# Loads one pair ahead, a new order on three queues, and norms spread by a step-0 column, in a linear-attention and ternary-FFN kernel

### Which function is being tuned?

```python
xn = x * rsqrt(mean(x * x) + eps)                 # x: 4096 tokens x 512
q, k, v = (silu(xn @ W.T) for W in (Wq, Wk, Wv))
g = sigmoid(xn @ Wg.T)
# chunks of 64 tokens, one after the other; kv: 512 x 512, starts at 0
s = (qt @ kt.T) * tril
ot = s @ vt + qt @ kv
kv = kv + kt.T @ vt
x = layernorm(x + (o * g) @ Wp.T)
# ternary(W) = clip(round(W / scale), -1, 1) * scale, scale = mean(|W|) + 1e-8
x = layernorm(x + (silu(x @ ternary(W_up).T) * (x @ ternary(W_gate).T)) @ ternary(W_down).T)
```

### What was edited?

Norms: before, GpSimd multiplied the identity by each of the two norms (two 128x128 diagonals per pair), and TensorE multiplied a matrix of ones by both in one matmul of 256 columns. After, TensorE takes the norm column with step 0 as the 128x128 weights and the identity as moving data, one matmul of 128 columns per chunk, without diagonals. The own four chunks are done likewise, without the diagonals of VectorE.

Loads: the x rows are issued one pair further ahead, the own rows and own x earlier. FFN pieces: the sums are dealt out so that no pair sums two pieces of the streaming slot. ScalarE squares the rows before it splits x, squares the own rows and splits the own x inside the last pair; VectorE takes the own x low parts earlier, and the low parts of the output weights and the FFN scales later. GpSimd computes the first norms between the combinations of the weights. The last output chunk is divided 384 and 128 instead of 256 and 256, the last norm subtracts and multiplies in one operation, and the epsilon is added on VectorE. Declarations, semaphores and small consequences are left out below.

```diff
@@ -43,7 +43,7 @@
 
-LAST_HALVES = [slice(0, D // 2), slice(D // 2, D)]
+LAST_PARTS = [slice(0, D - P), slice(D - P, D)]
 
...
@@ -134,8 +134,8 @@
          + [(t, STREAM + 1 + t % 2) for t in range(2 * PER_MAT, PIECES)])
-SUMS = {0: [0, 1, 16], 1: [2, 3, 4], 2: [5, 6, 7], 3: [17], 4: [8, 9], 5: [10, 11], 6: [14, 15], 7: [12, 13], 8: [18, 19],
-        9: [20, 21], 10: [22], 11: [23]}
+SUMS = {0: [0, 1, 2, 16], 1: [3, 4, 17], 2: [5, 6, 7], 3: [18], 4: [8, 9], 5: [10, 11], 6: [14, 15, 19], 7: [12, 13], 8: [20],
+        9: [21], 10: [22], 11: [23]}
 CODES = {3: [0, 1], 4: [2, 3], 5: [4, 5], 6: [6, 7], 8: [12, 13], 9: [10, 11], 10: [14, 15], 11: [8, 9]}
...
@@ -443,23 +441,25 @@
             load_piece(n)
-        sp.wait_ge(wlo_ready, 2 * KT)
+        load_rows(4)
+        load_x(2)
+        load_rows(5)
+        sp.wait_ge(bank_full, len(EARLY))
+        load_piece(STREAM)
         sp.wait_ge(traw_ready, 4)
         for n in range(RESIDENT + 2, RESIDENT + 4):
             load_piece(n)
-        sp.wait_ge(bank_full, len(EARLY))
-        load_piece(STREAM)
         for q in range(PAIRS):
-            if q + 2 < PAIRS:
+            if 0 < q and q + 3 < PAIRS:
+                load_rows(q + 5)
+            if 0 < q and q + 2 < PAIRS:
                 load_x(q + 2)
-                load_rows(q + 4)
             if q == PAIRS - 2:
+                sp.wait_ge(xlo_ready, 2 * (PAIRS - 1))
+                sp.dma_start(rows_own[:], x_own_rows).then_inc(rows_own_loaded, 16)
                 sp.wait_ge(ssq_ready, PREFIX)
                 for n in range(2):
                     load_late(XO + n)
-            if q == PAIRS - 1:
-                sp.wait_ge(xlo_ready, 2 * (PAIRS - 1))
-                sp.dma_start(rows_own[:], x_own_rows).then_inc(rows_own_loaded, 16)
             for n in loads_at(q):
...
@@ -540,15 +540,18 @@
 
-            pe.wait_ge(norms_ready, 2 * q)
+            pe.wait_ge(norm_ready, q)
+            pe.wait_ge(ident_ready, 1)
             if q == 1:
                 pe.wait_ge(bank_read, ORDER_ROWS["pv", FIRST])
             elif q == 2:
                 pe.wait_ge(bank_read, ORDER_ROWS["pv", FIRST + 1])
             else:
                 pe.wait_ge(quarter_silu, quarter(q - 2, V_A))
-            pe.matmul(norm_bank(q)[:, 0:2 * P], ones_r[:], norms_diagonal[:].rearrange("p c t -> p (c t)"), start=True, stop=True,
-                      skip_group_check=True).then_inc(norms_spread, 1)
+            for n, c in enumerate(chunks_of(q)):
+                mm = pe.matmul(norm_bank(q)[:, n * P:(n + 1) * P], norm[:, c:c + 1].broadcast_to((P, P)), ident_r[:], start=n == 0,
+                               stop=True, skip_group_check=True)
+            mm.then_inc(norms_spread, 1)
 
...
@@ -667,11 +670,11 @@
 
-        pe.wait_ge(diagonal_ready, TT)
+        pe.wait_ge(rms_own_ready, 1)
         free_bank(("n", 0))
         for t in range(TT):
-            mm = pe.matmul(bank(("n", 0))[:, t * P:(t + 1) * P], ones[:], diagonals[:, t, :], start=t == 0, stop=True,
-                           skip_group_check=True)
+            mm = pe.matmul(bank(("n", 0))[:, t * P:(t + 1) * P], rms_own[:, t:t + 1].broadcast_to((P, P)), ident[:], start=t == 0,
+                           stop=True, skip_group_check=True)
         mm.then_inc(row_spread, 1)
...
@@ -897,11 +900,13 @@
             act.wait_ge(abs_done, summed(t) - 1)
+            if summed(t) == PIECES:
+                act.wait_ge(ssq_own_ready, TT)
             act.activation(magnitudes[:], slot_of_piece(LOADS[first_load(t)][1]), ACT.Abs, accum_out=asum[:, t:t + 1]).then_inc(abs_done, 1)
 
         def square_own(t):
             act.wait_ge(rows_own_loaded, 16)
-            act.wait_ge(abs_done, PIECES)
+            act.wait_ge(abs_done, PIECES - 1)
             act.wait_ge(ssq_own_ready, t)
...
@@ -939,33 +946,32 @@
             high_of(q, K_A)
+            if q + 2 < PAIRS:
+                square_x(q + 2)
             if q + 1 < PAIRS:
                 split_x(q + 1)
+            else:
+                for t in range(TT // 2):
+                    square_own(t)
             keep(q, "P6", of_p6)
             if q + 1 < PAIRS:
                 split_combined(q + 1)
-            if q + 2 < PAIRS:
-                square_x(q + 2)
-            if q == PAIRS - 1:
-                for t in SUMS[q]:
-                    sum_piece(t)
+            else:
+                for t in range(TT // 2, TT):
+                    square_own(t)
+                act.wait_ge(ssq_own_ready, TT)
+                split_late(XO)
             keep(q, "P5", of_p1_p5)
-            if q < PAIRS - 1:
-                sum_piece(SUMS[q][0])
+            for t in SUMS[q][:1]:
+                sum_piece(t)
             silu_of(q, V_B)
             high_of(q, V_B)
+            for t in SUMS[q][1:]:
+                sum_piece(t)
             if q == PAIRS - 1:
-                for t in range(TT):
-                    square_own(t)
-                act.wait_ge(ssq_own_ready, TT)
-            else:
-                for t in SUMS[q][1:]:
-                    sum_piece(t)
+                split_late(XO + 1)
             silu_of(q, V_A)
             high_of(q, V_A)
-            if q == PAIRS - 1:
-                for n in range(2):
-                    split_late(XO + n)
         silu_of(PAIRS - 1, K_B)
...
@@ -1202,21 +1206,19 @@
                 low_combined(q + 1)
+            if q == PAIRS - 1:
+                low_late(XO)
             for t in CODES.get(q, [])[1:]:
                 code_piece(t)
             low_part(quarters(q)[V_B])
             for m in SUMMED_IN:
                 if SUMMED_IN[m] == q:
                     sum_of_mat(m)
-        for n in range(2):
-            low_late(XO + n)
-        dve.wait_ge(consts_ready, 3)
-        dve.wait_ge(rms_own_ready, 1)
-        for t in range(TT):
-            dve.tensor_scalar(diagonals[:, t, :], ident[:], rms_own[:, t:t + 1], None, ALU.mult).then_inc(diagonal_ready, 1)
+        low_late(XO + 1)
         add_up(PAIRS - 1, K_B)
         low_part(quarters(PAIRS - 1)[V_A])
         low_part(quarters(PAIRS - 1)[K_B])
+        dve.wait_ge(abs_done, PIECES)
         dve.wait_ge(row_spread, 1)
...
@@ -1246,15 +1248,14 @@
                 code_piece(LATE_CODES[m + 5])
-        ffn_scales()
-        for n in range(2):
-            low_late(WP + n)
-
         for t in range(KT):
             dve.wait_ge(kvhi_ready, t + 1)
             dve.tensor_tensor(kv[:, 1, t, :], state[t][:], kv[:, 0, t, :].bitcast(F32), ALU.subtract).then_inc(kvlo_ready, 1)
         for j in range(TT):
             low_part(("s", j))
+        for n in range(2):
+            low_late(WP + n)
+        ffn_scales()
         for m in range(KT):
...
@@ -1315,17 +1316,20 @@
             dve.wait_ge(mean2_ready, tt + 1)
-            dve.tensor_scalar(y32[:, tt, :], y32[:, tt, :], ln2[:, tt, 0:1], None, ALU.subtract).then_inc(centred, 1)
+            dve.tensor_scalar(ln2[:, tt, 1:2], ln2[:, tt, 1:2], LN_EPS, None, ALU.add).then_inc(var2_ready, 1)
+            if cols.stop < D:
+                left = y32[:, tt, cols.stop:D]
+                dve.tensor_scalar(left, left, ln2[:, tt, 0:1], None, ALU.subtract).then_inc(centred, 1)
             dve.wait_ge(rstd2_ready, tt + 1)
-            dve.wait_ge(centred, tt + 1)
-            dve.tensor_scalar(y32[:, tt, cols], y32[:, tt, cols], rstd2[:, tt:tt + 1], None, ALU.mult).then_inc(out_ready, 1)
+            dve.tensor_scalar(y32[:, tt, cols], y32[:, tt, cols], ln2[:, tt, 0:1], rstd2[:, tt:tt + 1], ALU.subtract,
+                              ALU.mult).then_inc(out_ready, 1)
 
         for tt in range(TT - 1):
             add_ffn(tt, work[tt][:], tt, slice(0, D))
             norm_out(tt, 1, slice(0, D))
-        for n, half in enumerate(LAST_HALVES):
-            add_ffn(TT - 1 + n, LAST_BANKS[n][:, 0:D // 2], TT - 1, half)
-        norm_out(TT - 1, len(LAST_HALVES), LAST_HALVES[0])
+        for n, half in enumerate(LAST_PARTS):
+            add_ffn(TT - 1 + n, LAST_BANKS[n][:, 0:half.stop - half.start], TT - 1, half)
+        norm_out(TT - 1, len(LAST_PARTS), LAST_PARTS[0])
 
...
@@ -1369,18 +1358,31 @@
             pool.wait_ge(norm_ready, q)
-            if q > 1:
-                pool.wait_ge(norms_spread, q - 1)
-            for n, c in enumerate(chunks_of(q)):
-                pool.tensor_scalar(norms_diagonal[:, n, :], ident[:], norm[:, c:c + 1].bitcast(F32), None, ALU.mult).then_inc(norms_ready, 1)
             pool.tensor_tensor(rest[:, cols], norm[:, cols].bitcast(F32), minus_one[:], ALU.pow).then_inc(inverse_ready, 1)
             pool.wait_ge(inverse_ready, q)
             pool.tensor_tensor(rest[:, cols], rest[:, cols], rms[:, cols], ALU.mult).then_inc(rest_ready, 1)
 
+        def combine_weights():
+
+            top, bottom = ([raw_vk[:, 2 * n:2 * n + 2, which, :] for which in (K_, V_)] for n in range(2))
+            pool.wait_ge(wlo_ready, 2 * KT)
+            t1, t2, t3, t4 = (t_raw[:, n] for n in range(4))
```

(54 more changed lines are left out.)

### What does the profiler show before the change?

How to read it: one execution, slowest core, us unless ns; L and a number is a source line. 1 busy time by engine, 2 the same in 40 slices (tenths; PEclk the granted TensorE clock), 3 DMA queues, 4 the chain that set the end, 5 groups by cost and what they waited for, 6 DMA issues and landing times.

```text
span 425.1 us, 5207 instructions; the slowest of 8 cores (415.5 to 425.1 us)
## 1 busy us (share of the span) xinstructions
PE 398.6 (94%) x1891; PEld 304.5 (72%) x1891; DVE 262.1 (62%) x381; ACT 223.6 (53%) x387; POOL 87.7 (21%) x122
## 2 busy tenths in 40 slices
PE   8998799999997999959999399999899999999994
PEld 7886688888786888848788288888688864444454
DVE  3478873778785884937785545887732642333473
ACT  4594859886767777737655545443511442223300
POOL 1099713305325223123200100000000400000021
PEclk9999699999998999979999699999899999999998
DMA  8999253305573502151530260325000000000011
GB/s 197 303 264 292 81 150 99 101 0 139 159 212 111 221 1 100 49 213 42 191 148 1 80 219 0 103 96 197 2 0 2 0 2 2 1 0 2 0 51 49
DMA packets 12410, 41.24 MB, mean 97 GB/s; under 512 B 1376, under 2 KB 1632, under 8 KB 12256
## 3 DMA queue, kind: packets, MB, share of 16 engines
q1 hardware_dynamic: 12384, 40.90, 30.5%
HBM read 39.85 MB, written 1.05 MB: 96 GB/s over the span
## 4 chain that ended last, share of the span: by engine, by line
PE 54%; DMA 7%; DVE 7%; ACT 4%; issue 3%; SPq 1%; POOLq 0%; POOL 0%; ACTq 0%
PE work L491 21%; PE state L491 13%; PE state L733 13%; PE work L740 6%; DMA rows<-x_rows 4%; DVE codes L1146 2%; DMA stage_s<-w_ffn 2%; DVE below L1144 1%; DMA stage_c<-w_ffn 1%; PE state L740 1%; ACT t L847 1%; ACT magnitudes L906 1%; DVE x_odd L1107 1%; PE work L706 1%; DVE kv L1255 1%
## 5 line engine op out<-in xcount | busy, mean ns | idle before, releaser
L491 PE MATMUL state<-kv_parts 128*128 128x512 f32 x336 | 84.9, 398 | 1.4 <-DVE kv_parts L1063 1.4
L491 PEld LDWEIGHTS state<-kv_parts 128*128 128x128 f32 x336 | 63.9, 193 | 15.5 <-DVE kv_parts L1063 2.0
L1063 DVE TENSOR_TENSOR kv_parts<-t,kv_parts 128x512 fp32r<-128x512 f32 x56 | 49.3, 890 | 27.7 <-ACT kv_parts L854 24.1
L733 PE MATMUL state<-yT,codes 128*128 128x512 f16 (+1 forms) x352 | 57.4, 321 | 0.0
L733 PEld LDWEIGHTS state<-yT,codes 128*128 128x128 fp8e4 x352 | 29.2, 98 | 26.3
L1397 POOL TENSOR_SCALAR ln<-ln 128x1 f32<-128x1 f32 x8 | 3.0, 372 | 164.9 <-DVE ln L1274 85.0
L847 ACT ACTIVATE t<-t,rest 128x512 f32<-128x512 f32 x33 | 23.7, 719 | 24.3 <-DVE t L1122 24.3
L491 PE MATMUL work<-w_t,x_odd 128*128 128x512 f32 x144 | 36.4, 395 | 0.0
L491 PE MATMUL work<-w_kv,x_even 128*128 128x512 f32 x138 | 35.8, 410 | 0.2 <-ACT of_p_p L865 0.2
L491 PEld LDWEIGHTS work<-w_kv,x_even 128*128 128x128 f32 x138 | 27.4, 200 | 6.5 <-ACT of_p_p L865 0.7
L491 PEld LDWEIGHTS work<-w_t,x_odd 128*128 128x128 f32 x144 | 27.7, 193 | 6.0
(11 more groups left out here) (159 smaller groups left out, 676.3 us busy)
## 6 DMA issues: line engine op xcount, KB each, us to landing
rows<-x_rows SPq DMA_DIRECT2D x14, 512.0 KB, 6.0
x_raw<-x_pairs SPq DMA_DIRECT2D x12, 512.0 KB, 5.8
stage_r<-w_ffn SPq DMA_DIRECT2D x10, 512.0 KB, 7.3
stage_e<-w_ffn SPq DMA_DIRECT2D x8, 512.0 KB, 4.5
stage_s<-w_ffn SPq DMA_DIRECT2D x8, 512.0 KB, 3.8
stage_c<-w_ffn SPq DMA_DIRECT2D x8, 512.0 KB, 3.9
late<-w_late SPq DMA_DIRECT2D x6, 512.0 KB, 5.2
raw_vk<-w_vk SPq DMA_DIRECT2D x8, 256.0 KB, 7.8
```

What stands on the lines that cost most here:

```text
L491: mm = pe.matmul(dst, lhs(a), rhs(b), start=start and n == 0, stop=stop and n == 2, skip_group_check=True)
L733: mm = pe.matmul(dst[:, cols], codes[:, which * ET + t, k * P:(k + 1) * P], yT[:, part, k, cols], start=part == 0 and k == 0, stop=part == ...
L1063: dve.tensor_tensor(parts_of(use, 1), slot32(use)[:, 0:cols], parts_of(use, 0).bitcast(F32), ALU.subtract).then_inc(lo_ready, 1)
```

### How fast was the old version?

| | us |
|---|---|
| time, median of 3 | 428.12 (425.41 to 428.43) |
| profiled execution, time | 426.94 |
| its span on the slowest core (core 5) | 425.1 |
| spans of the eight cores | 415.5 to 425.1 |
| TensorE busy in the span | 398.6 |
| ScalarE, VectorE, GpSimd busy | 223.6, 262.1, 87.7 |

### What was predicted before the run?

TensorE, busy nearly throughout, sets the end; 16.4 us of waits and 5.9 us of low clock, plus 1.5 us, less 4 us, gave 19.8 us. With other small waits the forecast was 407.5 us, range 400 to 415.

### Did it help?

The edit saved 6.0% of the run time.

| | before | after |
|---|---|---|
| time, median, us | 428.08 (425.41 to 428.43) | 402.5 (401.03 to 402.78) |
| profiled execution: time, its span, us | 426.94, 425.1 (core 5) | 402.21, 400.5 (core 0) |
| TensorE, ScalarE, VectorE, GpSimd busy, us | 398.6, 223.6, 262.1, 87.7 | 390.5, 221.5, 259.0, 75.2 |

The ratio is 0.9404, with an interval of 0.935 to 0.9457: 25.6 us off the median. The forecast was 407.5 us, 400 to 415. In some executions a die runs at a lower granted clock, whatever the kernel: one of the four behind the median of after took 422.57 us so, and the range and the ratio leave it out; three of the five of the kernel with the last pair as before, further down, carry such a clock into its median of 449.59 us.

What follows compares the result with a forecast made beforehand.

Steps and rivals of the forecast that it cites:

- The streamed sums: TensorE's 3.5 us wait behind ScalarE's silu comes of its 6.19 us wait for one pair's second streamed piece; it goes.
- The end of the prefix: TensorE's 6.8 us wait shrinks; about 2 us stay for the own x's second half, with 0.5 us of low clock.
- Low clock: Slow TensorE clock after three waits, 5.9 us, and an estimated 1.5 us behind late rows, counted as gain.
- The start: TensorE's 3.6 us wait for first norm diagonals goes; the first pair's wait for weights' low parts may keep 0.5 us.
- The norm spread: Two matmuls for one on TensorE, 11 times, an estimated 0.1 us each, costing 1 us.
- The tail: Gain below a microsecond, the shorter norm chain being partly paid by the narrow matmuls; counted as nothing.
- The late rows: TensorE's 2.5 us wait for the kept product comes of rows landing late; it goes with rows loaded a pair further ahead.
- the strongest way to the other side: Squares ahead of split in ScalarE's queue: late rows cost all 11 pairs 25 us, giving 433 us; chance of slower 0.02.

### Why was the prediction right, and where its sizes were off?

**Main cause.** TensorE does the same work; it waits less and runs less time at half its clock. Its idle time fell from 26.5 to 10.0 us, and the loss to a low clock, added up window by window, from 9.95 to 1.5 us. Together 25.0 us, against 24.6 us between the spans. What took the waits away is the order of loads and of queues, as runs with one part undone show. They are compared by the mean span of cores 2 and 3, where the kernel after has 397.6 us and the kernel before 418.9 to 419.5. With the sums of the FFN pieces alone dealt out as before it was 406.6 us (9.0 us more), with the last pair alone as before 404.2 us (6.6 us), with GpSimd's start alone as before 399.7 us (2.1 us), and with the loads of rows and x alone as before 420.1 us (22.5 us, the whole gain). The step-0 spread, put alone into the kernel before, brought 1.7 us of 418.9. These parts add up to far more than the 21.3 us gained on these cores, mainly because the loads are a condition of the other parts, as told below. The time fell by more, 25.6 us, since it goes by the slowest core, and before the change that core lost the most to a low clock and to late rows.

**The streamed sums: mechanism right, price too low.** The prediction said that ScalarE's wait for a second piece in one slot kept TensorE from its norm spread, for 3.5 us. With the old sums put back, ScalarE waited 6.20 us for that load again, and TensorE 3.5 us. But in the same two pairs TensorE also waited for low parts, 1.4 us in the trace of before; the prediction left that wait out. In the kernel before:

```profile
PE state L491 <- DVE kv_parts L1063: 1.4, 2, 0.7
```

With its low clock the undone part cost 9.0 us, where the prediction had 3.5 us of waiting and 1.7 us of clock. And the shared slot is not the whole of ScalarE's wait: in the run with the old sums the load left 3.2 us after the slot was free, because SyncE's queue held another load ahead of it. What an earlier issue would have brought was not measured.

**The end of the prefix: a mis-sized term.** The prediction kept 2 us of waiting and 0.5 us of low clock there, since half of the own x is still split after the last sum. The trace of after has 0.7 us and the clock at 1.00 from 215 to 220 us. With the last pair put back as before, but without diagonals, TensorE waited 2.6 us for the own norms and 2.2 us for the own x.

**Low clock: right in kind, low in size.** Counted were 5.9 us from three windows and 1.5 us estimated; 8.5 us went. Window by window, the late-row stretch lost 1.5 us as estimated (2.5 us busy at 0.50, 1.13 us at 0.88, 2.5 us at 0.94), and the stretch behind the silu 2.5 us, where one wide window at 0.83 had given 1.7: it left out the busy time between 187.5 and 190 us at 0.50. In the kernel before:

```profile
187.50:190.00 2.50, 1.71 (x4) 1.25 (x5) 0.98 (x2) 2.18 (x4) 0.00 (x0) 0.50 0.79 275
```

(The columns are start and end, length, the busy times of TensorE, its weight loads, VectorE, ScalarE and GpSimd, the granted clock, and DMA.) The Trainium skill, page "TensorE: Matmul & The Clock Gate", section "HAM oscillation — how this bites in real kernels", puts the penalty at the throttled duration times (1 - 1.2/2.4). The trace of before agrees within 0.3 us: twelve matmuls of 512 columns took 5.16 us at 45.12 us, at 0.50, and twelve like them 2.89 us at 55.55 us, at 1.00, so that the half clock cost 2.3 us, where half of 5.16 is 2.6.

**The start.** The first norms' wait of 3.6 us went, and 0.6 us for the first split x came up, near the 0.5 us that the prediction kept for the first pair. With GpSimd's start alone put back as before, less came back than the trace of before suggests, 2.1 us: the diagonals stayed out, the wait was only 1.7 us on core 2 and 2.3 us on core 3, and low clock followed on core 3 alone (1.5 us).

**The norm spread.** One steady pair took 163.47 - 148.36 = 15.11 us before and 139.31 - 124.10 = 15.21 us after, 0.1 us more, 11 times: the 1 us that was counted. It is paid in other pairs too: from the second on, all the spreads follow each other at 15.21 or 15.22 us in the kernel after.

**The tail: the prediction counted nothing, 0.6 us came.** It set the narrow matmuls against the shorter chain. But 32 matmuls of 128 columns took 1.95 us and 32 of 256 took 3.66 us, 61 and 114 ns each or 0.48 and 0.45 ns per column, so the narrow ones cost next to nothing, and the chain from the last sum to the store went from 2.86 to 2.29 us. The Trainium skill, page "TensorE: Matmul & The Clock Gate", section "Wait — 56ns, not 53.3ns?", has 55.6 ns for back-to-back matmuls of 128 columns; the 61 ns here, which hold the end of the last one, agree within 10%.

**The late rows, and the strongest way to the other side.** The prediction said that TensorE's waits for the kept product come of rows that land late. The trace of before shows the chain: ScalarE waits for the rows, squares them, copies the kept product at 130.74 us, and TensorE goes on at 131.37.

```profile
129.50 0.63 ACT L872 ACTIVATE rows<-rows 128x512 f32<-128x512 f32 x1 [3.82 <-DMA rows<-x_rows]
```

With the new loads alone, on the kernel before, this wait was gone on all eight cores, and the gain was 1.0 us. The prediction also named the danger: squares ahead of the split of x turn late rows into waits in the pairs, up to 433 us. The mechanism is real and didn't happen, since the loads stand far enough ahead. With the loads of rows and x alone as before, ScalarE waited for rows in nine places, TensorE five times for the kept product (11.8 us on core 3) and once for the split x (5.4 us), and the kernel took 428.3 us beside 431.29 us for before on the same chip: the whole gain gone. With the squares too put back it was 404.3 us on cores 2 and 3 in place of 420.1: 15.8 of the 22.5 us are late rows in front of the moved squares. The other 6.7 us lie for the most part in the first pair, where TensorE waited 4.8 and 3.7 us for the split x, with 1.4 and 1.5 us of low clock. There the old load order issues the rows only after GpSimd's weight combinations, and these end later with the first norms between them (39.51 us against 33.97 before). So the earlier rows are hardly a gain by themselves; they are what the new order on ScalarE and on GpSimd needs.

**The sum.** 16.4 us of waits and 1.4 that were left out, 8.5 us of clock, 0.6 us at the tail, less 0.7 at the end of the prefix, 0.6 at the first split and 1.1 for the spread give 24.5 us; the spans of the slowest cores differ by 24.6, and so close an agreement is partly luck, as these are two different cores. The prediction had 19.8 us in its sum and 20.6 us in its forecast, 5.0 us under the 25.6 of the median. The range held the time.

What stays open: how much the new place of the squares gains in the pairs by itself. In no run was it taken back with the new loads kept. Of the tail's three changes none was undone alone either.

### What carries over to other kernels?

A reorder in an in-order queue and the loads that feed it are one change: with rows a pair ahead the whole change was worth 21.3 us, and with the old loads nothing, while 14.6 us stayed when the squares went back with the loads. Look for this also where an engine only releases a load: moving GpSimd's norms up held back the rows that SyncE issues behind GpSimd. Where two streamed pieces share a slot, two uses of it in one stage put a whole load onto the queue. When a wait is priced, add the low clock behind it from narrow windows, and every smaller wait that hangs on the same late instruction.

### What was not expected of the hardware?

The same kernel's wait of nearly the same length was followed by a low clock on one core and not on another. In the kernel after, core 0 waited 2.2 us for kv and then ran at 0.79 and 0.53; when the same kernel was run again, core 2 waited 2.3 us at the same point, and its windows are (columns as above):

```profile
275.00:277.50 2.50, 0.50 (x5) 0.35 (x4) 2.28 (x4) 2.14 (x5) 0.00 (x0) 1.00 0.00 0
277.50:280.00 2.50, 2.24 (x10) 1.85 (x11) 1.30 (x4) 1.48 (x4) 0.00 (x0) 1.00 0.00 0
```

It is so within one execution too. In that of the kernel after, core 7 waited 2.0 us for kv and kept its clock (first line), and core 2 waited 1.8 us and did not (second line, after that 0.60):

```profile
277.50:280.00 2.50, 1.77 (x8) 1.47 (x9) 1.77 (x5) 1.12 (x3) 0.00 (x0) 1.00 0.00 0
277.50:280.00 2.50, 2.50 (x9) 1.96 (x9) 1.35 (x3) 1.70 (x4) 0.00 (x0) 0.72 0.00 0
```

In the kernel before, cores 3 and 7 both waited 2.8 us for the first norms; core 3 stayed at 1.00, core 7 fell to 0.74 and 0.58. So in these runs low clock behind a wait of 2 to 3 us was a chance, not a fixed price, and a sum that counts it in full on every core counts too much. The low parts of the output weights and the FFN scales were moved behind kv for this very wait. On the cores that ended last it was 2.1 us before and is 2.2 us after; over the eight cores it was 1.1 to 2.1 us (mean 1.7) and is 0.2 to 2.2 us (mean 1.2), and the slowest core is again one with a long one. Whether the move did this was not tested alone.
